# A transformer layer on eight cores: set-up without drains, early loads without waits, projection tiles among gate/up tiles, and a last tile in halves

## The chip, the cores and the metric

The kernel runs on the eight cores of one Trainium2 chip, each on its own 2,048 of the 16,384 tokens, with no exchange between cores. Time is device time in microseconds of the slowest core. Below, PE is TensorE (matmuls), DVE is VectorE, ACT is ScalarE, POOL is GpSimd, and SP is the sync engine, which here only issues DMAs.

## The reference

One layer in post-norm form: windowed attention (16 query heads, one shared key/value head of 64, windows of 256 tokens), then a gated feed-forward block with int8 weights, each followed by adding its input and a layer norm.

```python
q = x @ q_w.T                      # 1024 -> 16 heads of 64
k, v = split(x @ kv_w.T)           # one head of 64 each
for each window of 256 tokens and each head:
    o = softmax(q @ k.T / 8) @ v
x = layernorm(x + o @ proj_w.T + proj_b)
h = silu(x @ (w_gate / 127).T) * (x @ (w_up / 127).T)      # 1024 -> 3072
x = layernorm(x + h @ (w_down / 127).T)                    # 3072 -> 1024
```

## The kernel before

A core's 2,048 tokens are four chunks (c = 0 to 3) of 512, and a chunk is four row tiles (t) of 128. Matmuls are in bf16; loads on the POOL queue convert from float32 or int8 on the way.

**Order by hand.** Class `Prog` records every operation in program order with the slots it reads and writes, derives semaphore waits from them, and `replay` gives each engine its list. So each engine works strictly in recorded order, and an instruction that waits holds all that is behind it on its engine. POOL's list has its own arithmetic and all weight loads; SP's has the residual loads (`prefetch_x0`, L493) and the stores. On POOL each operation also waits for the one before it.

**Set-up** (L207 to L249). Three loads (half of X0, the K/V weights, the other half), then `setup_fn` on POOL: constants, two zeroed tiles, a drain (L212), two selects that make the identities, a drain (L219). Behind it POOL issues Q's eight weight loads, X1 and X2. PE runs 110 warm-up matmuls on the identity.

**Prologue.** For each chunk `emit_KV` (8 matmuls of 512 columns, then a transpose of V) and `emit_Q` for eight head pairs (8 matmuls each). Among them the attention of chunk 0 runs in slots (class `Attn`): slot k does the attention transposes of unit k-2 (`emit_AT`, 8 transposes into PSUM bank 7 and a copy by DVE), the scores of unit k, the value product of unit k-3, row maxima on DVE and exponentials on ACT of unit k, and the scaling of unit k-1 on DVE. A chunk has 16 units, 19 slots. `more_loads` (L632) issues X3, the projection weights wp, the bias, the first gate/up weights, the down weights wd and three residual loads after the first nine groups, since X3 goes into X0's buffer. Then projection tiles of chunk 0, the last ones after the attention.

**Projection tile** (`emit_proj`, L507): 16 matmuls, then `emit_ln` (L461): one DVE pass that adds the residual row (with the bias added by POOL, L500) and sums, a mean, a square with sum on ACT, variance and root on POOL (L478, L480), and, deferred by some ticks, the scaling on DVE (L484) and eight transposes on PE into bank 7 with a copy by DVE (L537) into the next chunk's X buffer. A tick is one step of the emission order.

**Chunk loop** (L689 to L718). 24 gate/up tiles (`emit_GU`, L550: 16 matmuls, a tanh on ACT, two DVE passes), with the next chunk's attention slots every 1.5 tiles, then four down tiles (`down_subs`, six steps of 8 matmuls, a layer norm, a store). The rest of the attention is emitted after down tile 0, and the next chunk's projection tiles stand behind down tiles 0, 1, 2 and 2. Three residual buffers (`rb`) rotate between projection and down tiles. The last chunk has neither attention nor projection.

Of the kernel before, what the change touches and what calls it, by code (L numbers as in the profile page):

```python
# [15 lines left out]
DM = 1024  # L16
# [12 lines left out]
NRB = 3  # L29
# [11 lines left out]
class Prog:  # L41
# [67 lines left out]
    def dma(self, body, sem, fn, reads=(), writes=(), note=""):  # L109
        assert body in ("gd", "sd")  # L110
        waits, cred = self._deps(body, reads, writes)
        return self._finish(body, sem, 16, fn, waits, cred, reads, writes, note)
# [26 lines left out]
def build_program():  # L139
# [14 lines left out]
    with ExitStack() as ctx:  # L154
# [3 lines left out]
        wkv_sb = sb("wkvsb", [128, DC, 128], BF16)  # L158
# [6 lines left out]
        vtmp_sb = sb("vtmp", [128, CT], BF16)  # L165
# [3 lines left out]
        junk_sb = sb("junk", [128, DM], BF16)  # L169
# [9 lines left out]
        ln_sb = sb("ln", [128, 4, 4], F32)  # L179
        psall = ctx.enter_context(nc.psum_tensor("ps", [128, 8, 512], F32))  # L180
# [5 lines left out]

        def xbuf(b):
            return X2_v if b == 2 else X_sb[:, b, :, :]
# [12 lines left out]

        CONSTS = [0.0, 1.0, -0.5]
# [4 lines left out]
        def setup_fn(g):  # L207
            for i, cv in enumerate(CONSTS):
                g.memset(cpool[:, i:i + 1], float(cv))
            g.memset(identB[:, :], 0.0)  # L210
            g.memset(identB2[:, :], 0.0)
            g.drain()  # L212
            g.affine_select(out=identB[:, :], in_=identB[:, :],
                            compare_op=ALU.not_equal, fill=1.0, base=0,
                            pattern=[[-1, 128]], channel_multiplier=1)
            g.affine_select(out=identB2[:, :], in_=identB2[:, :],
                            compare_op=ALU.not_equal, fill=1.0, base=-64,
                            pattern=[[-1, 64]], channel_multiplier=1)
            g.drain()  # L219
            return g.nop()  # L220
# [4 lines left out]
        def ld_x(c, b, k0, k1, sem):  # L225
# [3 lines left out]
        XK = {b: tuple(f"X{b}k{k}" for k in range(DC)) for b in range(3)}  # L229

        ld_x(0, 0, 0, 4, "xa")
        ld("wkv", wkv_sb[:, :, :], wkv_d.rearrange("p (k f) -> p k f", k=DC),
           ("wkv",), "ld wkv")
        ld_x(0, 0, 4, 8, "xb")
        P.op("g", setup_fn, writes=("consts", "ident"), note="setup")
        for j in range(NPAIR):
            ld(f"wq{j}", wq_v[:, j, :, :],
               wq_d[j, :, :].rearrange("p (k f) -> p k f", k=DC),
               (f"wq{j}",), f"ld wq{j}")
        ld_x(1, 1, 0, 8, "xc1")  # L240
        ld_x(2, 2, 0, 8, "xc2")

        def warm_fn(t):
            last = None
            for _ in range(110):
# [21 lines left out]
        def tick():  # L267
            clk[0] += 1
# [18 lines left out]
        XB_OF = {0: 0, 1: 1, 2: 2, 3: 0}  # L287

        def emit_KV(c):
# [14 lines left out]
            def vtr():  # L304
# [7 lines left out]
                P.op("t", fn, reads=("vtmp", "ident"), writes=("pb7",), note=f"VT c{c}")  # L312
# [140 lines left out]
        rb_ctr = [0]  # L453

        def next_rb():
            rb_ctr[0] += 1
            return rb_ctr[0] % NRB

        ln_ctr = [0]

        def emit_ln(pb, in1, in1_slot, rb, scale, note):  # L461
# [12 lines left out]
            P.op("c", lambda s: s.activation(junk_sb[:, :], r, AF.Square,  # L474
                                             bias=st(1), accum_out=st(2)),
                 reads=(f"rb{rb}", f"lnb{lp}"), writes=("junk", f"lnc{lp}"),
# [14 lines left out]
        rb_of = {}  # L491

        def prefetch_x0(c, t, after=()):  # L493
            rb = next_rb()
            rb_of[(c, t)] = rb
            row0 = c * CT + t * 128
            P.dma("sd", f"rb{rb}", lambda s: s.dma_start(
                rb_sb[:, rb, :], xtm_d[row0:row0 + 128, :]),
                reads=after, writes=(f"rb{rb}",), note=f"x0 c{c}t{t}")
            P.op("g", lambda g: g.tensor_tensor(rb_sb[:, rb, :], rb_sb[:, rb, :],  # L500
# [6 lines left out]
        def emit_proj(c, t, d_out=3, d_tr=4):  # L507
            pb, rb = next_pair(), rb_of[(c, t)]
# [11 lines left out]
            out = emit_ln(pb, rb_sb[:, rb, :], f"rb{rb}", rb, 1.0, f"LN1 c{c}t{t}")  # L520
            xi = x2_slot(c, t)
# [54 lines left out]
        def down_subs(c, t):  # L576
# [19 lines left out]
            def epi():  # L596
                rb, xi = next_rb(), x2_slot(c, t)
                row0 = c * CT + t * 128
                out = emit_ln(pb, x2s_sb[:, xi, :], f"x2s{xi}", rb, FS,
# [11 lines left out]
        st = [0.0]  # L611

        def paced(att, items, first, per):
            nxt = first
            for i, f in enumerate(items):
                f()
                tick()
                while att is not None and not att.done() and i >= nxt:
                    att.slot()
                    nxt += per  # L620

        def drain(att):
            while att is not None and not att.done():
                att.slot()
# [7 lines left out]
        def more_loads():  # L632
            ld_x(3, 0, 0, 8, "xa")
            for h in range(2):
                ld(f"wp{h}", wp_sb[:, 4 * h:4 * h + 4, :], wp_d[:, 4 * h:4 * h + 4, :],
                   (f"wp{h}",), "ld wp")
            ld("brep", brep_sb[:, :], brep_d[:, :], ("brep",), "ld brep")
            for gm in range(NWGU):
                ld_wgu(gm)
            for h in range(3):  # L640
                ld(f"wd{h}", wd_sb[:, 8 * h:8 * h + 8, :], wd_d[:, 8 * h:8 * h + 8, :],
                   (f"wd{h}",), "ld wd")
            for t in range(NRB):
                prefetch_x0(0, t, ("wp1",))
        att = Attn(0, (0, 2))
        dense = list(pro)
        seq = []
        for i, f in enumerate(dense):
            seq.append(f)
            if i == 8:  # L650
                seq.append(more_loads)
# [130 lines left out]
```

How the kernel before makes its waits and increments, by code:

```python
            def body(eng):  # L126
                for (btag, fn, waits, sem, amt, note) in self.ops:
                    if btag not in tags:
                        continue
                    for (s, val) in waits:
                        eng.wait_ge(semh[s], val)
                    last = fn(eng)
                    assert last is not None, f"op {note} returned no instruction"
                    last.then_inc(semh[sem], amt)
# [595 lines left out]
            def sync_body(eng):  # L730
                mk(("sd",))(eng)
                for i in range(NRB):
                    eng.wait_ge(semh[f"rb{i}"], P.cnt[f"rb{i}"])
```

## Time and profile before

| | us |
|---|---|
| three runs: median (lowest, highest) | 808.71 (808.34, 839.53) |
| the profiled execution | 806.39 |
| span of its slowest core, core 6 (others from 802.3) | 804.8 |
| busy on that core: PE, DVE, ACT, POOL | 721.8, 402.8, 250.7, 125.8 |

The span runs from the first to the last instruction of a core; the execution's own time is a little longer. PE's busy time is that of matmuls that overlap, so a busy PE need not be at its peak. Weight loads into PE stand apart and overlap its matmuls. The granted clock is given as a share of PE's full 2.4 GHz.

### The profile page before, as it was taken

Reading aid. Unit: us, or ns where it says so; the run is one execution under the profiler, and the core shown is the slowest. Engines: PE = TensorE matmul, PEld = TensorE weight load, DVE = VectorE, ACT = ScalarE, POOL = GpSimd, SP = SyncE. Lnnn points to the kernel's source line nnn. Section 1 sums busy time; section 2 is a strip of 40 time slices with the busy share of each in tenths; the row PEclk is TensorE's granted clock in tenths of the full one; section 3 lists DMA queues with packets and bytes.
Section 4 is the critical chain, followed back from the end, with each engine's and each line's share of the span. In section 5 each row is a group of like instructions: output and inputs, shape, how many; then the busy total and the mean of one; then the engine's idle time right before and its main releaser. Section 6 shows DMA issues by size and latency. Waiting matters only on the chain.

```text
span 804.8 us, 11778 instructions; the slowest of 8 cores (802.3 to 804.8 us)
## 1 busy us (share of the span) xinstructions
PE 721.8 (90%) x4048; PEld 341.6 (42%) x4126; DVE 402.8 (50%) x812; ACT 250.7 (31%) x757; POOL 125.8 (16%) x207
## 2 busy tenths in 40 slices
PE   2878888999999997999999979999999979999993
PEld 2434443444444443444444434444444434444441
DVE  0367673467675332577774323777772334344221
ACT  0356442244443120444442112444441112111110
POOL 4020401011111121211120231111111121111000
PEclk9999999999999998999999998999999989999997
DMA  6979710233331121533330211533321114443011
GB/s 101 158 104 307 285 54 1 78 105 132 118 119 53 53 68 37 186 130 122 114 132 1 99 58 55 182 127 115 126 80 53 53 52 158 143 149 127 1 53 53
DMA packets 21370, 83.34 MB, mean 104 GB/s; under 512 B 2368, under 2 KB 2368, under 8 KB 20288
## 3 DMA queue, kind: packets, MB, share of 16 engines
q0 software_dynamic: 16704, 65.81, 27.7%
q1 hardware_dynamic: 4608, 16.78, 6.0%
q8 instruction: 34, 0.56, 0.3%
q14 instruction: 24, 0.20, 0.1%
HBM read 54.53 MB, written 8.39 MB: 78 GB/s over the span
## 4 chain that ended last, share of the span: by engine, by line
PE 47%; DVE 20%; ACT 12%; issue 9%; DMA 8%; POOL 3%; DVEq 0%; SPq 0%; POOLq 0%; ACTq 0%
PE ps L255 44%; ACT eb L361 8%; DVE nm L354 6%; DVE tb L561 5%; DMA rb<-xtm 5%; DVE at L397 3%; DMA wpsb<-wp 3%; DVE rb L466 2%; ACT tb L558 2%; POOL rb L500 1%; PE ps L531 1%; ACT junk L474 1%; PE ps L246 1%; PE ps L390 1%; DVE x2s L484 1%
## 5 line engine op out<-in xcount | busy, mean ns | idle before, releaser
L255 PE MATMUL ps<-xb,wgu_sb 128*128 128x512 bf16 x1496 | 336.3, 379 | 3.1 <-issue 1.4
L255 PEld LDWEIGHTS ps<-xb,wgu_sb 128*128 128x128 bf16 x1536 | 146.5, 98 | 179.7 <-issue 9.0
L255 PE MATMUL ps<-wdres,hbuf 128*128 128x512 bf16 x746 | 174.4, 386 | 1.2
L361 ACT ACTIVATE eb<-ps,nm 128x256 bf16<-128x256 f32 x256 | 118.0, 473 | 133.8 <-DVE rr L371 118.5
L561 DVE SCALAR_TENSOR_TENSOR tb<-tb,ps 128x512 f32<-128x512 f32 x96 | 65.9, 686 | 112.1 <-ACT tb L558 112.1
L255 PEld LDWEIGHTS ps<-wdres,hbuf 128*128 128x128 bf16 x768 | 74.9, 99 | 90.1 <-issue 7.3
L474 ACT ACTIVATE junk<-rb,ln 128x1024 bf16<-128x1024 f32 x32 | 36.7, 1148 | 211.3 <-DVE ln L472 211.3
L545 POOL DMA_DIRECT2D wgu_sb<-wgu x96 | 52.7, 551 | 314.0 <-PE ps L255 200.1
L354 DVE TENSOR_REDUCE nm<-ps 128x4 f32<-128x1024 f32 x64 | 77.8, 1215 | 0.0
L558 ACT ACTIVATE tb<-ps 128x512 f32<-128x512 f32 x96 | 56.1, 603 | 68.7 <-PE ps L255 68.7
L565 DVE SCALAR_TENSOR_TENSOR hbuf<-tb,ps 128x512 bf16<-128x512 f32 x96 | 66.0, 688 | 18.0 <-PE ps L255 10.2
L375 DVE TENSOR_SCALAR eb<-eb,rr 128x256 bf16<-128x256 bf16 x256 | 58.4, 291 | 7.0
L466 DVE SCALAR_TENSOR_TENSOR rb<-ps,x2s 128x1024 f32<-128x1024 f32 x16 | 19.6, 1225 | 82.5 <-PE ps L255 82.5
L255 PE MATMUL ps<-wpsb,qo 128*128 128x512 bf16 x251 | 57.0, 379 | 0.3
L397 DVE COPY at<-ps 128x1024 bf16<-128x1024 bf16 x64 | 43.9, 686 | 20.0 <-PE ps L390 20.0
L415 ACT ACTIVATE qo<-ps 128x256 bf16<-128x256 f32 x64 | 24.6, 384 | 88.9 <-PE ps L255 88.7
L361 ACT ACTIVATION_READ_ACCUMULATOR eb<-ps,nm 128x1 f32 x256 | 52.0, 203 | 0.0
L390 PE MATMUL ps<-identB,eb 128*128 128x128 bf16 x512 | 39.3, 220 | 13.2 <-DVE eb L375 10.7
L255 PE MATMUL ps<-xb,hbuf 128*128 128x512 bf16 x185 | 46.1, 400 | 2.5 <-ACT qo L327 0.9
L500 POOL TENSOR_TENSOR rb<-rb,brep_sb 128x1024 f32<-128x1024 f32 x16 | 37.7, 2354 | 63.8 <-DMA rb<-xtm 59.9
L390 PEld LDWEIGHTS ps<-identB,eb 128*128 128x128 bf16 x512 | 33.0, 98 | 31.5 <-issue 20.6
L478 POOL TENSOR_SCALAR ln<-ln 128x1 f32<-128x1 f32 x32 | 6.1, 192 | 248.6 <-ACT junk L474 248.5
(51 smaller groups left out, 325.6 us busy)
## 6 DMA issues: line engine op xcount, KB each, us to landing
wgu_sb<-wgu POOLq DMA_DIRECT2D x96, 512.0 KB, 3.5
rb<-xtm SPq DMA_DIRECT2D x16, 512.0 KB, 4.7
y<-rb SPq DMA_DIRECT2D x16, 512.0 KB, 3.1
wdres<-wd POOLq DMA_DIRECT2D x3, 2048.0 KB, 38.9
hbuf<-wq POOLq DMA_DIRECT2D x8, 256.0 KB, 7.8
xb<-xfc POOLq DMA_DIRECT2D x2, 1024.0 KB, 14.5
wpsb<-wp POOLq DMA_DIRECT2D x2, 1024.0 KB, 20.0
xb<-xfc POOLq DMA_DIRECT2D x2, 512.0 KB, 8.7
```

The lines of the kernel that those rows point to most:

```text
L255: last = t.matmul(o, l, r, start=st_, stop=sp, tile_position=tpos)
L354: P.op("v", lambda v: v.tensor_reduce(nm_sb[:, par, :], bank2(sb0).rearrange("p a (t u) -> p (a t) u", t=2), AX.X, ALU.max, negate=True), ...
L361: P.op("c", lambda s, x=x, h=h, wt=wt: s.activation(e_sb[:, ep, x, :], bank(sb0 + h)[:, wt * 256:(wt + 1) * 256], AF.Exp, bias=nm_sb[:, pa ...
L375: P.op("v", lambda v, x=x: v.tensor_scalar_mul(e_sb[:, ep, x, :], e_sb[:, ep, x, :], rr_sb[:, par, x:x + 1]), reads=(f"E{ep}_{x}", f"rr{pa ...
L390: last = t.transpose(bankB(7)[:, off:off + 128], e_sb[:, ep, 2 * h + wt, c * 128:(c + 1) * 128], identB[:, :])
L397: P.op("v", lambda v: v.tensor_copy(at_sb[:, ap_, :, :], bankB(7)[:, 0:1024].rearrange("p (x w) -> p x w", x=4)), reads=("pb7",), writes=( ...
L474: P.op("c", lambda s: s.activation(junk_sb[:, :], r, AF.Square, bias=st(1), accum_out=st(2)), reads=(f"rb{rb}", f"lnb{lp}"), writes=("junk ...
L500: P.op("g", lambda g: g.tensor_tensor(rb_sb[:, rb, :], rb_sb[:, rb, :], brep_sb[:, :], ALU.add), reads=(f"rb{rb}", "brep"), writes=(f"rb{r ...
L545: P.dma("gd", f"wgu{q}", lambda g: g.dma_start(wgu_sb[:, q, :, :, :], wgu_d[m, :, :, :].rearrange("p a (k f) -> p a k f", k=DC)), writes=( ...
L558: P.op("c", lambda s: s.activation(tb_sb[:, tb, :], bank(pb)[:, 0:CT], AF.Tanh, scale=0.5 * FS), reads=(f"pb{pb}",), writes=(f"tb{tb}",), ...
L561: P.op("v", lambda v: v.scalar_tensor_tensor(tb_sb[:, tb, :], tb_sb[:, tb, :], 1.0, bank(pb)[:, 0:CT], ALU.add, ALU.mult), reads=(f"pb{pb} ...
L565: P.op("v", lambda v: v.scalar_tensor_tensor(H_v[:, m, :], tb_sb[:, tb, :], 0.5 * FS * FS, bank(pb + 1)[:, 0:CT], ALU.mult, ALU.mult), rea ...
```

## The change

- **Set-up without drains:** constants, zeroed tiles and selects become single recorded operations; an activation on ACT behind the constants brings the table load forward; 56 warm-up matmuls instead of 110.
- **Early loads wait for nothing:** X3 gets a place of its own (in the last third of wd, which is then loaded after the prologue); wp, X3, bias, gate/up and two thirds of wd are issued with the first loads. The K/V weights and the V buffer move into two of the x2s slots; the square's unused output goes into the tile's x2s slot.
- **Four residual buffers:** 0 and 1 for projection tiles (0 to 3 in chunk 0), 2 and 3 for down tiles. Residual load (`ld_x0`) and bias addition (`add_b`) become separate steps.
- **Projection tiles 0 and 1** of the next chunk stand behind gate/up tiles 17 and 20, tiles 2 and 3 behind down tiles 0 and 1; attention slots come every 1.45 positions. A gate/up or projection tile counts as two ticks.
- **The last tile by column halves** (`last_tile`): half 0 is finished up to its square while PE computes half 1; variance from the two halves' sums, the root by ACT's Sqrt, the rest on DVE, two stores, one on SP's and one on ACT's queue.

```diff
-        def setup_fn(g):
+        def consts_fn(g):
...
-            g.memset(identB[:, :], 0.0)
-            g.memset(identB2[:, :], 0.0)
-            g.drain()
...
-            g.drain()
-            return g.nop()
...
+        P.op("g", consts_fn, writes=("consts",), note="consts")
+        P.op("g", lambda g: g.memset(identB[:, :], 0.0), writes=("ident",), note="zero")
+        P.op("g", lambda g: g.memset(identB2[:, :], 0.0), writes=("ident2",), note="zero")
+        P.op("g", lambda g: g.affine_select(
...
+        P.op("c", lambda s: s.activation(cpool[:, 4:5], cpool[:, 0:1], AF.Exp),
+             reads=("consts",), writes=("cpw",), note="table")
+        for j in range(NPAIR):
+            ld_wq(j)
         ld_x(1, 1, 0, 8, "xc1")
         ld_x(2, 2, 0, 8, "xc2")
+        for h in range(2):
+            ld(f"wp{h}", wp_sb[:, 4 * h:4 * h + 4, :], wp_d[:, 4 * h:4 * h + 4, :],
+               (f"wp{h}",), "ld wp")
+        ld_x(3, 3, 0, 8, "xc3")
+        ld("brep", brep_sb[:, :], brep_d[:, :], ("brep",), "ld brep")
...
-            for _ in range(110):
+            for _ in range(56):
...
+        def proj_rb(c, t):
+            return t if c == 0 else t % 2
+
+        def down_rb(c, t):
+            return 2 + t % 2
...
-        def emit_proj(c, t, d_out=3, d_tr=4):
+        def emit_proj(c, t, d_out=3, d_tr=5):
...
+        more_loads()
+        for t in range(NTC):
+            ld_x0(0, t, ("wp1",))
+        per = 1.6
...
+            if i == 16:
+                P.fence(XK[1], xs(1))
+                for t in range(NTC):
+                    add_b(0, t)
...
+        P.fence(XK[3], ("wd2",))
...
+        ld("wd2", wd_sb[:, 16:24, :], wd_d[:, 16:24, :], ("wd2",), "ld wd")
...
+            att = Attn(c + 1, (5,))
+            pos, nxt = [0.0], [0.0]
+
+            def step(w):
+                pos[0] += w
+                while not att.done() and pos[0] > nxt[0]:
+                    att.slot()
+                    nxt[0] += 1.45
+
+            for m in range(HC):
+                emit_GU(c, m)
+                tick(2)
+                step(1.0)
+                if m in (8, 10):
+                    ld_x0(c + 1, (m - 8) // 2)
+                if m in (12, 14):
+                    add_b(c + 1, (m - 12) // 2)
+                if m in (17, 20):
+                    t = 0 if m == 17 else 1
+                    emit_proj(c + 1, t, 3, 5)
+                    tick(2)
+                    step(1.0)
+                    defer(4, lambda t=t: ld_x0(c + 1, t + 2))
+                    defer(9, lambda t=t: add_b(c + 1, t + 2))
+            for t in range(NTC):
+                for f in down_subs(c, t):
+                    f()
+                    tick()
+                    step(0.5)
+                if t == 0:
+                    while not att.done():
+                        att.slot()
+                if t < 2:
+                    emit_proj(c + 1, t + 2)
+                    tick(2)
             flush()
```

The last tile, after the matmuls of each half `n`:

```diff
+                P.op("v", lambda v, n=n: v.scalar_tensor_tensor(
+                    r[:, half(n)], bank(pb + n), FS, x2s_sb[:, xi, half(n)],
+                    ALU.mult, ALU.add, accum_out=st(n)),
...
+                P.op("c", lambda s, n=n: s.activation(
+                    x2d_sb[:, half(n)], r[:, half(n)], AF.Square, bias=st(2),
+                    accum_out=st(3 + n)),
...
+                if n == 0:
+                    P.op("c", lambda s: s.activation(cpool[:, 4:5], cpool[:, 1:2], AF.Sqrt),
+                         reads=("consts",), writes=("cpw",), note="table")
...
+            P.op("c", lambda s: s.activation(st(9), st(8), AF.Sqrt, scale=RN, bias=st(7)),
+                 reads=("lt8", "lt7"), writes=("lt9",), note="last std")
+            P.op("v", lambda v: v.reciprocal(st(10), st(9)),
...
+                P.dma(("sd", "cd")[n], f"last{n}", lambda s, n=n: s.dma_start(
+                    y_d[row0:row0 + 128, half(n)], r[:, half(n)]),
+                    reads=(f"rbh{n}",), note=f"store last {n}")
```

## Rows read from the trace of the kernel before

**Rows 1.** Stretches: us, busy of each engine (instructions), granted clock, DMA share, GB/s.

```profile
0.00:26.24 26.24, 10.83 (x122) 9.69 (x123) 0.69 (x1) 0.28 (x1) 8.17 (x24) 1.00 0.79 109
26.24:146.69 120.45, 101.68 (x635) 47.53 (x645) 72.89 (x158) 54.09 (x173) 18.25 (x23) 0.96 0.56 145
146.69:666.80 520.11, 485.36 (x2731) 228.09 (x2784) 285.39 (x585) 175.95 (x550) 84.05 (x129) 0.98 0.28 95
666.80:791.31 124.51, 123.93 (x566) 56.25 (x575) 41.64 (x64) 19.18 (x32) 14.63 (x29) 1.00 0.31 106
791.31:804.80 13.49, 0.00 (x1) 0.00 (x0) 2.20 (x4) 1.24 (x2) 0.74 (x2) 0.63 0.10 39
```

**Rows 2.** Timeline, PE's transposes that waited: prologue (three), first middle chunk (three).

```profile
100.27 0.61 PE L531 MATMUL ps<-identB,x2s 128*128 128x128 bf16 x8 [1.77 <-DVE x2s L484]
...
101.82 0.96 PE L390 MATMUL ps<-identB,eb 128*128 128x128 bf16 x8 [0.94 <-DVE xb L537]
...
138.94 0.61 PE L531 MATMUL ps<-identB,x2s 128*128 128x128 bf16 x8 [2.81 <-DVE x2s L484]
...
253.22 0.61 PE L390 MATMUL ps<-identB,eb 128*128 128x128 bf16 x8 [1.68 <-DVE eb L375]
...
274.07 0.61 PE L531 MATMUL ps<-identB,x2s 128*128 128x128 bf16 x8 [1.20 <-DVE x2s L484]
...
310.41 0.80 PE L531 MATMUL ps<-identB,x2s 128*128 128x128 bf16 x6 [5.84 <-DVE x2s L484]
```

**Rows 3.** Stretches behind two of those waits, columns as in rows 1.

```profile
138.90:142.90 4.00, 3.96 (x18) 1.78 (x19) 1.41 (x2) 0.34 (x1) 0.74 (x2) 0.57 0.00 0
310.40:313.60 3.20, 3.19 (x14) 1.70 (x15) 1.41 (x2) 0.48 (x2) 0.74 (x2) 0.51 0.02 5
```

**Rows 4.** Line L212, the set-up's drain: duration ns, start us.

```profile
L212 POOLq DRAIN  x1: 11000/11000/11000, 2.5 to 2.5; - x1
```

**Rows 5.** Timeline, set-up: start, us, engine, line, operation, tiles [idle before <-releaser].

```profile
2.80 0.55 POOL L223 DMA_DIRECT2D xb<-xfc  x1
...
13.68 0.29 POOL L213 TENSOR_SCALAR_AFFINE_SELECT identB<-identB 128x128 bf16<-128x128 bf16 x1 [9.94 <-issue]
...
14.40 8.95 PE L246 MATMUL ps<-identB 128*128 128x128 bf16 x110 [14.40 <-POOLq L220]
...
14.79 4.26 POOL L223 DMA_DIRECT2D hbuf<-wq  x8 [0.62 <-issue]
...
25.96 1.28 ACT L299 ACT_TABLE_LOAD   x1 [25.96 <-DVE vtmp L297]
```

**Rows 6.** DMA issues, one each: X0's second half, Q's first and eighth weights; landing.

```profile
xb<-xfc POOLq DMA_DIRECT2D x1, 512.0 KB, 10.5
...
hbuf<-wq POOLq DMA_DIRECT2D x1, 256.0 KB, 3.5
...
hbuf<-wq POOLq DMA_DIRECT2D x1, 256.0 KB, 12.5
```

**Rows 7.** Groups of 512-wide passes: busy us, mean ns, idle before.

```profile
L561 DVE SCALAR_TENSOR_TENSOR tb<-tb,ps 128x512 f32<-128x512 f32 x96 | 65.9, 686 | 112.1 <-ACT tb L558 112.1
...
L558 ACT ACTIVATE tb<-ps 128x512 f32<-128x512 f32 x96 | 56.1, 603 | 68.7 <-PE ps L255 68.7
```

**Rows 8.** Timeline behind the last matmul, two instructions of DVE.

```profile
791.42 1.23 DVE L466 SCALAR_TENSOR_TENSOR rb<-ps,x2s 128x1024 f32<-128x1024 f32 x1 [5.56 <-PE ps L255]
...
792.76 0.15 DVE L472 TENSOR_SCALAR ln<-ln 128x1 f32<-128x1 f32 x1
```

**Rows 9.** Page, part 6: residual loads and stores, us to landing (median).

```profile
rb<-xtm SPq DMA_DIRECT2D x16, 512.0 KB, 4.7
y<-rb SPq DMA_DIRECT2D x16, 512.0 KB, 3.1
```

**Rows 10.** Line L723, the program's end: POOL's drain, ns and start us.

```profile
L723 POOLq DRAIN  x1: 9889/9889/9889, 794.7 to 794.7; - x1
```

**Rows 11.** Line L497, residual loads: landing us, min/median/max.

```profile
DMA to landing us min/median/max: 3.9/4.7/24.2
```

More of the change, by code:

```diff
@@ L28 @@
 NWGU = 4
-NRB = 3
+NRB = 4
 NX2 = 6
@@ L227, in ld_x, with ld_wq @@
                tuple(f"X{b}k{k}" for k in range(k0, k1)), f"ld x{c}")
[L229 to L236, printed above, removed]
+        XK = {b: tuple(f"X{b}k{k}" for k in range(DC)) for b in range(4)}
+        def ld_wq(j):
             ld(f"wq{j}", wq_v[:, j, :, :],
@@ L632, in more_loads, with start_proj @@
         def more_loads():
[L633 to L637, printed above, removed]
             for gm in range(NWGU):
                 ld_wgu(gm)
-            for h in range(3):
+            for h in range(2):
                 ld(f"wd{h}", wd_sb[:, 8 * h:8 * h + 8, :], wd_d[:, 8 * h:8 * h + 8, :],
                    (f"wd{h}",), "ld wd")
-            for t in range(NRB):
-                prefetch_x0(0, t, ("wp1",))
         att = Attn(0, (0, 2))
[L646 to L651, printed above, removed]
-        n_hold = 5
-        head, hold = seq[:-n_hold], seq[-n_hold:]
-        def wait_fence_x1():
-            P.fence(XK[1], xs(1))
-        per = 1.55
+        n_hold = 5
+        head, hold = pro[:-n_hold], pro[-n_hold:]
+        started = 0
+        def start_proj(c, t):
+            emit_proj(c, t)
+            tick()
+        more_loads()
+        for t in range(NTC):
+            ld_x0(0, t, ("wp1",))
+        per = 1.6
         nxt = 2.0
-        started = {"p": 0}
         for i, f in enumerate(head):
@@ L687, in build_program @@
         P.fence(XK[0], xs(0))
+        P.fence(XK[3], ("wd2",))
+        P.fence(("wkv",), ("x2s4",))
+        P.fence(("vtmp",), ("x2s5",))
+        ld("wd2", wd_sb[:, 16:24, :], wd_d[:, 16:24, :], ("wd2",), "ld wd")
         for c in range(NCK):
             last = c == NCK - 1
-            att = None if last else Attn(c + 1, (5,))
-            paced(att, [lambda m=m: emit_GU(c, m) for m in range(HC)], 0, 1.5)
             if last:
-                for t in range(NTC):
+                for m in range(HC):
+                    emit_GU(c, m)
+                    tick(2)
+                for t in range(NTC - 1):
                     for f in down_subs(c, t):
@@ L733, in sync_body @@
                     eng.wait_ge(semh[f"rb{i}"], P.cnt[f"rb{i}"])
+                for n in range(2):
+                    eng.wait_ge(semh[f"last{n}"], P.cnt[f"last{n}"])
             block.sync(sync_body)
```

170 lines of the change are left out of this document (92 added, 78 removed).

## The prediction

> **What bounds the kernel now.** I read three views in this order: busy time by stage, the waits of PE inside each stage, and the ends of the program.
>
> The stages are cut where PE starts a new kind of work [rows 1]. The last one before the tail is the yardstick: 576 matmuls of 512 columns, PE busy 123.93 of 124.51 us, clock 1.00, so 0.216 us a matmul with nothing to gain. The three middle chunks hold 3 x 576 such matmuls (373.2 us), 3 x 64 of the output projection (41.5 us), and 70.7 us of attention and transposes. PE is idle there for 520.11 - 485.36 = 34.8 us. The projection prologue is idle for 18.8 of 120.45 us. The set-up takes 26.24 us, up to the first query group (Q below), and the tail 13.49 us after the last matmul, with PE empty. So PE bounds the middle, and what can be won is its gaps and the two ends.
>
> The gaps have names. In the first middle chunk PE waited 1.68 us for the normalised scores of an attention that was being finished slot on slot, 1.20 us for the normalised rows of projection tile 0, and 5.84 us for those of a later tile [rows 2], whose residual load had come late. After that last wait the granted clock was 0.51 (the lower of its two levels, 1.2 GHz) for 3.2 us of PE work [rows 3]. The other two chunks repeat this. In the prologue the same wait stands twice, 1.77 and 2.81 us [rows 2]; behind the second, the clock was 0.57 over 4.0 us [rows 3].
>
> **Set-up.** POOL's drain began at 2.5 and took 11.0 us [rows 4]. The third load was issued at 2.80 and took 10.5 us [rows 5, 6], so it landed at 13.3 and the drain ended 0.2 later: the drain waits for loads, which the identity does not need. Only then come the selects (13.68), the warm-up (14.40, 8.95 us), the loads of Q's weights (from 14.79) [rows 5] and the first Q group (26.24). Without it POOL is free at 3.35 (third issue plus 0.55), and its five short instructions should give an identity near 5 (estimate). 56 of 110 warm-up matmuls take 8.95 x 56/110 = 4.6 us, or at most all 8.95 if they run at half clock, so they end between 9.6 and 14. The bound becomes the loads: X0 complete at 13.3 as before, then Q's weights, no longer held back. Their first landed at 14.79 + 3.5 = 18.3; the eighth was issued at 18.5 and landed 12.5 later at 31.0 [rows 5, 6], so 1.81 us apiece. The first now lands at 13.3 + 1.8 = 15.1, and the V transpose ahead of Q adds little: Q starts at 15.4, a gain of **10.8 us**. Bounds: a full 3.5 us for that load, and pauses that leave the clock low for some 24 matmuls (0.216 us each, 5.2 us), cut it to about 4; it cannot exceed 11.2. The later loads stay ahead of PE only narrowly: eight Q groups of 1.73 us and four attention slots of some 1.3 (70.7 us over 48 slots and 12 row transposes) want X1 no earlier than 15.4 + 19.0 = 34.4; at 1.81 us per 256 KB it lands at 13.3 + 12 x 1.81 = 35.0. What of that cover is missing, 0.6, lies within the bounds.
>
> **Prologue.** The early table load takes 1.28 us out of the first K eviction [rows 5]; one Q group waited on it, I take 0.9. With four residual buffers all four loads go out once wp1 has landed, and all four bias additions precede the first normalisation on POOL; so the waits of 1.77 and 2.81 us go, and the clock dip behind the second, (1 - 0.57) x 3.96 = 1.7 us. Sum 7.2 us: 120.45 becomes **113.2**. Bounds: 2 (residual loads late, a rival) and 11 (other short waits go too).
>
> **Middle chunks.** Two projection tiles move between gate/up tiles (16 matmuls, 3.46 us each); the other two follow down tiles 0 and 1. All their instructions still run: 64 matmuls, four normalisations, 32 transposes, four loads on SP and four additions on POOL. Gone are the three waits, 1.68 + 1.20 + 5.84 = 8.7, and the dip, half of 3.2 = 1.6: 10.3 us. Back comes this: the transposes of rows 0 and 1 now stand directly ahead of an attention slot (counting positions, slots fall behind gate/up tiles 19 and 22, just where those transposes are issued). Both use PSUM bank 7, so the attention's transposes wait for the copy out of it. The prologue shows that wait at 0.94 us [rows 2]. Here two DVE passes of a gate/up tile, 0.686 us each [rows 7], stand ahead of the copy in DVE's queue: up to 0.94 + 1.37 = 2.3. I take 1.8, nearer the upper end, twice a chunk: 3.6, and 0.3 for slots every 1.45 instead of 1.5 tiles. Net 6.4 us a chunk, three times 19.2: 520.11 becomes **500.9**. Bounds: 2.2 a chunk (both collisions at 2.3 and each with a dip of 1.6) to 10.3.
>
> What else moves there is covered. The chain behind a projection (1.23 us of DVE [rows 8], square, variance, root, scaling) has two gate/up tiles, 6.9 us, before PE wants its rows. On POOL the additions and variances stand ahead of weight loads, which are issued three tiles (10.4 us) ahead. SP's residual loads are issued four tiles (13.8 us) before the addition that waits for them and land in 4.7 us [rows 9]. The third down-weight load, moved behind the prologue because X3 lies in its place, has the whole gate/up stage; POOL issues it before the chunk's weight loads, which wait for the same projections anyway. Buffers that now share space cost nothing, since their next writers come tens of us later.
>
> **Last chunk.** 576 matmuls either way, each with its own weight load: **124.5** us. Column halves only reorder them.
>
> **Tail.** Now: DVE 1.23 from 791.42 [rows 8], then square, variance, root, scaling and a store one after the other; the store takes 3.1 us [rows 9], but the program ends with a drain of POOL that starts at its last instruction, 794.7, and takes 9.9 us [rows 10], to 804.6. After: half 0 hides under half 1's 24 matmuls (5.2 us). Behind the last matmul come a half pass of DVE (0.69) and a half square on ACT (0.60), both as other 512-wide rows [rows 7]; five short steps (sum, root, reciprocal and two more) at 0.15, the 128x1 row [rows 8], plus 0.1 of hand-over, 1.3 (the root has no row; between 0.15 and the 0.60 of a whole ACT pass); two half scalings, 0.9, below the 1.23 row; a store of half the size, 2.6 (between 2 and 3.1); hand-overs 0.3: **6.4**. POOL's last instruction is then that of the tile before, 48 matmuls (10.4 us) earlier, so its drain ends at 804.6 - 10.4 = 794.2, 2.9 after the last matmul, and is covered; without that cover the end would stay at 13.3. Gain 7.1 us, bounds 5 and 8.
>
> On the root the page "ScalarE: Activation LUTs" of the Trainium skill (section "Table sets: the hidden batching unit") speaks against the change: exp and sqrt lie in different table sets, and each change of set costs a load. The kernel hides one such load under half 1. The section does not say whether the square lies in sqrt's set; if not, two more loads stand in the tail, 1.28 us each by our row, and the total below would be 2.6 higher. No row here shows it.
>
> **Sum.** 15.4 + 113.2 + 500.9 + 124.5 + 6.4 = 760.4 us of span, against 804.8. The profiled execution took 806.39, 1.6 more than its span, so 762.0; it was 0.3% quicker than the median of 808.71, which would make it 764 on the scale of the runs. I take 763, between the two.
>
> **Rivals.**
> - *No collisions.* DVE gets to the copy in time: chunks win 10.3 each, 11.7 us more: 751. For: the prologue's 0.94. Against: DVE's queue. Chance 0.15.
> - *Collisions with clock dips.* Each pause at bank 7 also drops the clock for 3.2 us, 1.6 lost; six make 9.6: 773. For: the dip behind the 2.81 us wait. Against: these pauses are shorter. 0.11.
> - *Residual loads starve.* The four loads on SP share the DMA engines with all the early loads; the longest landing is 24.2 us [rows 11] against a median of 4.7. All four additions now stand ahead of the first variance on POOL, and DVE waits for that: half of the 24.2, some 12 us: 775. 0.08.
> - *The set-up is not freed.* If POOL's selects are held by the issued loads themselves and not by the drain, warm-up and Q stay near 24 to 26, and 9 us stay lost: 772. For: nothing ran on POOL in the 11 us. Against: the drain's end at the landing. 0.06.
> - *POOL becomes the bound*, the other side. An addition that waits for its residual load holds the weight loads behind it. The leads are 13.8 + 10.4 = 24.2 us, just the longest landing seen. To eat the 44 us won, each of 12 loads must land 3.7 us later still, at 28 us: 808 or more. Against: the median of 4.7. 0.02.
>
> **Numbers.** The forecast has 0.58; its own range (terms off by a few us, the table loads) is 756 to 771. The range 749 to 779 takes in the first four rivals and leaves out about 0.1. A measurement of this kernel tells about 2% (16 us) from no change, and only several rivals together reach 792. Faster 0.95, same 0.03, slower 0.02.
>
> **What would show it.** Right: no long idle on POOL before the selects, the first Q group near 15; the chunks' waits for normalised rows gone, new waits of the attention's transposes on the copy of 1 to 2.5 us, two a chunk; clock 1.00 through the chunks; the last store's landing and not POOL's drain at the end, 6 to 7 us after the last matmul. Wrong: Q after 20, POOL waiting for residual loads in the chunks, PE waiting for gate/up weights, or more than two table loads on ACT.

## The result, and the profile after it

The changed kernel takes 796.83 us (median of four runs, lowest 795.43) against 809.13 for the kernel before in the same job: a ratio of 0.985, 95% interval [0.984, 0.987]. That is a gain of 12.3 us where 46 were forecast, and outside the range. In several jobs one to three runs, in which the cores of one die ran at a lower clock, stay out of the ratio; the medians given here hold them and move by at most 0.8 us without them.

The stages of the profiled execution, cut as in [rows 1], and two stretches inside the prologue; columns as there.

```profile
0.00:17.01 17.01, 7.76 (x68) 6.15 (x69) 0.69 (x1) 1.84 (x3) 13.65 (x34) 0.97 0.83 116
17.01:146.50 129.49, 108.04 (x646) 49.46 (x645) 75.94 (x158) 52.85 (x172) 12.36 (x12) 0.91 0.52 129
146.50:662.63 516.13, 492.60 (x2785) 228.18 (x2784) 290.75 (x585) 176.59 (x550) 85.86 (x130) 0.98 0.29 99
662.63:787.10 124.47, 124.47 (x577) 56.27 (x575) 42.48 (x67) 21.48 (x36) 14.63 (x29) 1.00 0.32 106
787.10:793.87 6.77, 0.02 (x1) 0.00 (x0) 2.66 (x10) 1.11 (x3) 0.00 (x0) 0.78 0.21 79
16.12:22.95 6.83, 6.24 (x18) 2.34 (x19) 1.33 (x3) 1.19 (x2) 0.00 (x0) 0.50 1.06 159
74.14:80.97 6.83, 5.51 (x28) 2.40 (x29) 3.66 (x9) 2.80 (x10) 0.00 (x0) 0.50 0.70 288
```

| stage, us | before | forecast | after |
|---|---|---|---|
| set-up, to the first Q group | 26.24 | 15.4 | 17.01 |
| prologue, to the first gate/up tile | 120.45 | 113.2 | 129.49 |
| three middle chunks | 520.11 | 500.9 | 516.13 |
| last chunk | 124.51 | 124.5 | 124.47 |
| behind the last matmul | 13.49 | 6.4 | 6.77 |

The two ends came out nearly as forecast. The first gate/up tile stands where it stood (146.50 against 146.69): the prologue gave back all that the set-up had won. The middle gained 4.0 of 19.2 us. The granted clock of the prologue fell from 0.96 to 0.91. Over 129.49 us that is up to 11.7 us lost to the clock against up to 4.8 before, an estimate that counts stretches in which PE waits anyway; so it can be most of the 9 us by which the prologue grew.

**Set-up.** The timeline of PE at the start (start, us, engine, line, operation, tiles, idle before):

```profile
4.78 5.42 PE L261 MATMUL ps<-identB 128*128 128x128 bf16 x56 [4.78 <-POOL identB L238]
10.86 1.02 PE L270 MATMUL ps<-xb,x2s 128*128 128x512 bf16 x4 [0.66 <-DMA x2s<-wkv]
14.73 1.02 PE L270 MATMUL ps<-xb,x2s 128*128 128x512 bf16 x4 [2.85 <-DMA xb<-xfc]
...
17.01 6.54 PE L270 MATMUL ps<-xb,hbuf 128*128 128x512 bf16 x16
```

The identity is there at 4.78 instead of 14.40 [rows 5], and the bound is a load, as forecast, but X0's second half (14.7 us, reckoned at 13.3) and not Q's first weights: behind it stand four key/value matmuls, the copy of V and its transposes, and Q waits for nothing more. The warm-up ends at 10.2, PE waits for that load, and Q's first 16 matmuls run at half clock: 6.54 us where 3.63 would do.

**The prologue's new waits**, and two of the middle, in PE's timeline:

```profile
67.87 0.61 PE L405 MATMUL ps<-identB,eb 128*128 128x128 bf16 x8 [2.42 <-DVE eb L390]
...
74.08 0.34 PE L323 MATMUL ps<-identB,x2s 64*128 64x64 bf16 x4 [3.11 <-DVE x2s L312]
...
87.90 2.72 PE L270 MATMUL ps<-wpsb,qo 128*128 128x512 bf16 x6 [3.81 <-ACT eb L376]
...
240.31 0.61 PE L405 MATMUL ps<-identB,eb 128*128 128x128 bf16 x8 [1.38 <-DVE xb L550]
...
326.75 0.61 PE L270 MATMUL ps<-krep,qo 64*128 64x256 bf16 x4 [2.26 <-ACT eb L376]
```

The wait at 87.90 is that of projection tile 0, which wants banks 2 and 3 of PSUM, the memory that matmuls write to, right behind the slot whose scores lie in them. The waits at 67.87 and 74.08 have their cause on POOL and DVE. First POOL's bias additions, then DVE's passes of the same time:

```profile
62.55 2.35 POOL L514 TENSOR_TENSOR rb<-rb,brep_sb 128x1024 f32<-128x1024 f32 x1 [46.68 <-DMA brep_sb<-brep]
65.10 2.34 POOL L514 TENSOR_TENSOR rb<-rb,brep_sb 128x1024 f32<-128x1024 f32 x1 [0.20 <-POOL rb L514]
```

```profile
61.94 1.22 DVE L369 TENSOR_REDUCE nm<-ps 128x4 f32<-128x1024 f32 x1
...
63.34 4.38 DVE L390 TENSOR_SCALAR eb<-eb,rr 128x256 bf16<-128x256 bf16 x4
67.64 0.68 DVE L346 TENSOR_SCALAR qo<-ps 128x512 bf16<-128x512 f32 x1
```

All four had waited for the bias, whose load was issued behind sixteen others at 12.06 and landed some 50 us later, so they come in one row; two more follow at 67.65 and 70.20. Four scaling passes take 4.38 us together, and the next four, beside the last addition, 2.62; elsewhere 0.87. A pass that reads PSUM (67.64) is not stretched. So a scaling from SBUF (a core's main on-chip memory) to SBUF seems to stand still while POOL adds. The Trainium skill ("GPSIMD Engine Reference", section "Specifications") says that POOL shares its SBUF interfaces with VectorE and that instructions in a two-port mode or with two SBUF inputs contend; "VectorE: DVE Perf Modes" (section "Why PSUM operands drop a tier") says that a PSUM operand rules such a mode out. The trace agrees with both, and its rows give the size.

**The middle.** The second collision of the first middle chunk, in the timeline of all engines:

```profile
254.41 2.36 POOL L514 TENSOR_TENSOR rb<-rb,brep_sb 128x1024 f32<-128x1024 f32 x1
254.73 2.60 DVE L499 TENSOR_SCALAR x2s<-rb,ln 128x1024 bf16<-128x1024 f32 x1
...
258.91 0.68 DVE L574 SCALAR_TENSOR_TENSOR tb<-tb,ps 128x512 f32<-128x512 f32 x1
259.69 0.69 DVE L578 SCALAR_TENSOR_TENSOR hbuf<-tb,ps 128x512 bf16<-128x512 f32 x1
260.30 0.68 DVE L550 COPY xb<-ps 128x1024 bf16<-128x1024 bf16 x1
...
261.13 0.61 PE L405 MATMUL ps<-identB,eb 128*128 128x128 bf16 x8 [2.45 <-DVE xb L550]
```

The addition makes the row scaling last 2.60 us, so everything behind it on DVE is late; the row transposes start 0.47 us late, at 258.08, and the attention's transposes wait for their copy, behind the two gate/up passes, exactly in the order forecast.

**The tail.** POOL's end drain (line L796: ns, start), then the timeline behind the last matmul:

```profile
L796 POOLq DRAIN  x1: 9896/9896/9896, 780.2 to 780.2; - x1
```

```profile
787.22 0.69 DVE L644 SCALAR_TENSOR_TENSOR rb<-ps,x2s 128x512 f32<-128x512 f32 x1 [4.22 <-PE ps L270]
...
789.24 0.29 ACT L672 ACTIVATE lt<-lt 128x1 f32<-128x1 f32 x1 [0.41 <-DVE lt L670]
...
790.99 0.38 ACTq L681 DMA_DIRECT2D y<-rb  x1
```

The drain still takes 9.9 us [rows 10] but starts at 780.2 and ends at 790.1, ahead of the last store. There are two table loads in all, at 3.62 and 783.93, so the square does not call for a third.

### The profile page after: what moved, and what is told of

It reads as the page before. It is cut to its first block, busy times and chain, and to the rows that moved or that the text cites. A ratio compares the mean times of both kernels' runs of the same rounds, so it can differ in the third digit from the quotient of the medians.

```text
span 793.9 us, 11730 instructions; the slowest of 8 cores (788.4 to 793.9 us)
## 1 busy us (share of the span) xinstructions
PE 732.9 (92%) x4072; PEld 340.1 (43%) x4072; DVE 412.5 (52%) x821; ACT 253.9 (32%) x763; POOL 126.5 (16%) x205
## 4 chain that ended last, share of the span: by engine, by line
PE 62%; DVE 18%; ACT 10%; issue 7%; DMA 1%; DVEq 0%; POOL 0%; ACTq 0%; POOLq 0%
PE ps L270 60%; ACT eb L376 7%; DVE nm L369 5%; DVE tb L574 4%; DVE at L412 3%; PE ps L405 2%; ACT tb L571 2%; DMA xb<-xfc 1%; DVE x2s L499 1%; DVE eb L390 1%; DVE rb L481 1%; DVE xb L550 1%; PE ps L544 1%; DVE rr L386 0%; DVE hbuf L578 0%
## 5 line engine op out<-in xcount | busy, mean ns | idle before, releaser
L270 PE MATMUL ps<-xb,wgu_sb 128*128 128x512 bf16 x1536 | 348.4, 385 | 0.0
L270 PEld LDWEIGHTS ps<-xb,wgu_sb 128*128 128x128 bf16 x1536 | 148.2, 99 | 185.8 <-issue 20.1
L270 PE MATMUL ps<-wdres,hbuf 128*128 128x512 bf16 x832 | 184.2, 380 | 0.0
L270 PEld LDWEIGHTS ps<-wdres,hbuf 128*128 128x128 bf16 x832 | 80.7, 98 | 96.8 <-issue 2.0
L489 ACT ACTIVATE x2s<-rb,ln 128x1024 bf16<-128x1024 f32 x31 | 35.6, 1148 | 184.5 <-DVE ln L487 184.5
L578 DVE SCALAR_TENSOR_TENSOR hbuf<-tb,ps 128x512 bf16<-128x512 f32 x96 | 66.0, 688 | 18.6 <-PE ps L270 11.3
L390 DVE TENSOR_SCALAR eb<-eb,rr 128x256 bf16<-128x256 bf16 x256 | 61.3, 302 | 6.8
L270 PE MATMUL ps<-wpsb,qo 128*128 128x512 bf16 x256 | 59.4, 387 | 4.4 <-ACT eb L376 3.8
L270 PEld LDWEIGHTS ps<-wpsb,qo 128*128 128x128 bf16 x256 | 24.8, 99 | 35.7 <-issue 8.3
```

The source lines that it names most:

```text
L270: last = t.matmul(o, l, r, start=st_, stop=sp, tile_position=tpos)
L390: P.op("v", lambda v, x=x: v.tensor_scalar_mul(e_sb[:, ep, x, :], e_sb[:, ep, x, :], rr_sb[:, par, x:x + 1]), reads=(f"E{ep}_{x}", f"rr{pa ...
L489: P.op("c", lambda s: s.activation(x2s_sb[:, xi, :], r, AF.Square, bias=st(1), accum_out=st(2)), reads=(f"rb{rb}", f"lnb{lp}"), writes=(f" ...
L578: P.op("v", lambda v: v.scalar_tensor_tensor(H_v[:, m, :], tb_sb[:, tb, :], 0.5 * FS * FS, bank(pb + 1)[:, 0:CT], ALU.mult, ALU.mult), rea ...
```

## The experiments

All were timed against the kernel before, whose median was 809.0 to 809.5 us in every job, so medians can be compared. "Changed" is the changed kernel, 796.8 us. The smallest gains against it, a5 and a6, are clear of the spread but not by much: their slowest run lies 1.1 us below its fastest.

| run | edit | median us | ratio to before, 95% |
|---|---|---|---|
| a1_x2t_late | changed, row transposes away from slots | 782.1 | 0.967 [0.964, 0.969] |
| a2_no_bias | changed, no additions | 782.5 | 0.968 [0.966, 0.970] |
| a3_pair | changed, other bank pair | 787.7 | 0.974 [0.972, 0.976] |
| a4_slots | changed, second slot later | 811.3 | 1.003 [1.001, 1.004] |
| a5_warm110 | changed, 110 warm-up matmuls | 793.5 | 0.982 [0.980, 0.983] |
| a6_spread | changed, prologue additions apart | 793.3 | 0.981 [0.979, 0.983] |
| b1_setup | before, new set-up alone | 800.5 | 0.991 [0.988, 0.993] |
| b2_tail | before, last tile by halves alone | 801.3 | 0.991 [0.990, 0.993] |
| c1_all | changed, a1 + a3 + a5 + a6 | 769.5 | 0.952 [0.950, 0.954] |
| c2_add_late | c1, later additions in chunks | 773.2 | 0.957 [0.955, 0.960] |
| c3_slots | c2, slots spaced anew | 771.1 | 0.954 [0.952, 0.956] |
| c4_slots_only | c1, slots spaced anew | 769.3 | 0.950 [0.949, 0.952] |

### The two ends alone

b1_setup is the kernel before with the new set-up code; b2_tail is the kernel before with `last_tile` for the last tile.

> The kernel before with the drain-free set-up alone (single recorded operations, early table load, 56 warm-up matmuls); its later loads, residual loads, chunks and tail are as they were. Theory A (the set-up's gain is real and was eaten by the prologue's new costs: four additions back to back, a projection tile that wants banks still held, a start at half clock): here only the half clock can come, so of the 9 us that Q starts earlier 5 to 9 arrive at the end: 800 to 804 us against 809. Theory B (whatever starts earlier waits later for the loads of X1, X2 and wp): the first gate/up tile stays at 146 to 147 us, 808 to 809.

> The kernel before with the last tile by column halves alone. Theory A (the old end was POOL's drain of 9.9 us behind the last variance; with POOL's last instruction a tile earlier the store's landing ends the program): from the last matmul to the end 6.4 to 6.8 us instead of 13.5, the drain ends 2 to 3 us behind the last matmul: 802 us against 809. Theory B (the drain begins only when the last down matmuls or stores are done, whatever POOL did last): 13 us stay, 808 to 809.

Both gained: 8.5 and 7.7 us. The first, in PE's timeline:

```profile
4.77 5.77 PE L249 MATMUL ps<-identB 128*128 128x128 bf16 x56 [4.77 <-POOL identB L229]
...
17.78 6.52 PE L258 MATMUL ps<-xb,hbuf 128*128 128x512 bf16 x16
```

Q starts at 17.78 instead of 26.24, at half clock too, and the first gate/up tile at 140.29 instead of 146.69: the old prologue keeps 6.4 of the 8.5 us that the set-up gives. The second, its end drain (line L789):

```profile
L789 POOLq DRAIN  x1: 9892/9892/9892, 785.5 to 785.5; - x1
```

It ends at 795.4, 2.9 us behind the last matmul (792.45) and covered; the span ends 6.7 us behind it. So theory A holds in both, and the ends are worth 16.2 us. The changed kernel gained 12.3: if the two ends add, its other parts, forecast at 26 us of gain, cost about 4.

### Row transposes away from the slots

```diff
-                    emit_proj(c + 1, t, 3, 5)
+                    emit_proj(c + 1, t, 3, 10 if t == 0 else 8)
```

> The changed kernel with one edit: in the middle chunks the eight transposes of the normalised rows of projection tiles 0 and 1 are recorded five and three ticks later, so that they come behind the attention slot and not directly ahead of it. Theory A (bank 7): in the changed kernel the attention's transposes behind those rows wait 1.4 to 1.6 us (tile 0) and 2.4 to 2.6 us (tile 1) in each of three chunks, and the clock is at its lower level for 3.4 to 6.8 us behind, half of it lost. Without the collision 3 x (1.5 + 2.5 + 1.7 to 3.4) = 17 to 22 us go; some of it may come back as the same wait at another slot, so I expect 777 to 785 us instead of 796.8. Theory B (the attention's own chain of DVE and ACT sets how fast slots can follow each other): the wait moves on to the scores or transposes of the next slot, the sum of PE's waits a chunk stays, and the time stays within 3 us of 796.8.

It took 14.8 us off. In the profiled execution the middle chunks take 500.2 us instead of 516.1, and on that core the clock never falls in them (columns as in the stages above). Two of PE's rows in the first chunk follow:

```profile
146.92:647.14 500.22, 483.41 (x2786) 225.73 (x2785) 290.05 (x585) 176.10 (x550) 85.62 (x130) 1.00 0.30 102
```

```profile
251.86 0.61 PE L405 MATMUL ps<-identB,eb 128*128 128x128 bf16 x8
...
257.68 0.61 PE L405 MATMUL ps<-identB,eb 128*128 128x128 bf16 x8 [1.31 <-DVE eb L390]
```

No attention transpose waits for the rows' copy (L550) any more. What is left at that place is 1.31 us a chunk for normalised scores, behind a row scaling that still takes 2.59 us beside the addition. Theory A: the collision at bank 7, with the lower clock behind it, cost the middle 15.9 us.

### The additions on POOL

```diff
     def add_b(c, t):
-        rb = proj_rb(c, t)
-        P.op("g", lambda g: g.tensor_tensor(...)
+        return
```

> The changed kernel without the addition of the projection bias: POOL's 128x1024 addition onto each of 16 residual rows is left out, everything else stands. Theory A (POOL and DVE get in each other's way): DVE's scaling passes beside those additions, four of which took 4.38 us and four 2.62 us each instead of 0.88, return to 0.88; with them PE's waits of 2.42 and 3.11 us and half of the 6.8 us at the lower clock behind them go: 9 us from the prologue (from the first Q group to the first gate/up tile 129.5 becomes 120 to 122), and up to 0.6 us a chunk: 786 to 789 us. Theory B (those passes were slow because of what ACT or PE did at the same time): they stay long, and the time stays within 2 us of 796.8. Theory C (the additions delayed POOL's other work, not DVE): the passes stay long, yet PE's waits for normalised rows shrink.

It took 14.3 us off, and every scaling pass was back at its usual length, as in this row of DVE:

```profile
64.30 0.88 DVE L390 TENSOR_SCALAR eb<-eb,rr 128x256 bf16<-128x256 bf16 x4
```

So theory A holds as to the mechanism, and its places were wrong: the chunks gained 10.6 us (505.6 instead of 516.1) and the prologue's end came only 2.7 us earlier (3.9 by the medians of the eight cores). There PE's wait of 2.42 us was gone and that of 3.11 was 1.52, but behind this shorter one the clock was at its lower level just as long (0.50 from 71.6 to 78.4), so it falls there without the additions too. In the chunks the wait for the rows' copy fell from 2.45 to 1.28 us, and behind none of these waits did the clock of that core fall. a1 and a2 thus shorten the same stall, so their gains should not add; no run has both.

```diff
-                for t in range(NTC):
-                    add_b(0, t)
+                add_b(0, 0)
+            if i == 19:
+                add_b(0, 1, ("Q0_4",))
...
```

(and so for tiles 2 and 3, behind Q groups 4 and 7 of chunk 2)

> The changed kernel with the prologue's four bias additions kept but set apart in time: the first as soon as the bias has landed, the others each behind a Q group of chunk 2 (groups 0, 4 and 7). Theory A (an addition on POOL stretches whatever DVE pass stands beside it, so four back to back hit two attention units in a row): single additions still stretch one pass each by 1.5 to 2 us, but the waits of 2.42 and 3.11 us shrink to about 1 us each and the lower clock at 74 to 81 us goes: 3 + 3.4 = 6 us, 791 us. Theory B (every addition costs the same wherever it stands): the same waits come back at three other places, 795 to 798.

It took 3.5 us off by medians, 5.0 between the profiled executions. POOL's first addition and a DVE pass in it and the scaling behind it:

```profile
63.39 2.35 POOL L514 TENSOR_TENSOR rb<-rb,brep_sb 128x1024 f32<-128x1024 f32 x1 [47.55 <-DMA brep_sb<-brep]
```

```profile
64.92 0.68 DVE L412 COPY at<-ps 128x1024 bf16<-128x1024 bf16 x1
...
66.93 0.87 DVE L390 TENSOR_SCALAR eb<-eb,rr 128x256 bf16<-128x256 bf16 x4
```

This addition met only passes that read PSUM, and none was stretched; of the other three, one stretched a group of four scalings, to 1.21 us. That is less than theory A expected, since it reckoned 1.5 to 2 us for each. The first gate/up tile starts 3.8 us earlier by the medians of the eight cores. The lower clock at 74 to 81 only moved to 79 to 86, around the wait for the bank pair, which a6 left in place.

### Bank pair and warm-up

a3: `pair_ctr = [1]` instead of `[0]`. a5: `range(110)` instead of `range(56)`.

> The changed kernel with the rotation of PSUM bank pairs begun one step further, so that projection tile 0 of the prologue writes banks 0 and 1 and not 2 and 3, which the scores of the slot just before it hold. Theory A: PE's wait of 3.81 us for ACT's exponentials ahead of that tile goes, with half of the 3.4 us at the lower clock behind it: 5.5 us, 791.3 us. Theory B (the slot behind it wants the other pair and waits for the projection's pass on DVE instead, or the same 3.8 us stand ahead of the next scores): nothing to 2 us, 795 to 797.

> The changed kernel with 110 warm-up matmuls instead of 56. In the changed kernel the 56 end at 10.2 us, PE waits 2.85 us for the second half of X0, and from 16.12 to 22.95 the clock is at its lower level, just where the first Q groups stand; 110 should fill the time up to about 14. Theory A (the clock fell for the idle time that the shorter warm-up left): the lower level at 16 to 23 us goes, worth half of it, 3.4 us: 793.4 us instead of 796.8. Theory B (it fell for the waits behind the first key/value group, 1.1 us for the copy of V and the like): it stays, and the time is 796 to 798.

a3 took 9.1 us off, more than theory A's 5.5. PE's row of the tile shows no wait:

```profile
83.61 3.63 PE L270 MATMUL ps<-wpsb,qo 128*128 128x512 bf16 x16
```

The two spells at the lower clock behind it (at 87.8 and 118.5, 3.4 us each) are gone as well, and the first gate/up tile starts at 139.95. Of the 9.1, 6.5 lie in the prologue (7.4 by the medians of the eight cores). The rest lies in the chunks, where the edit only exchanges the two pairs: two spells at the lower clock there instead of five, and why is not shown. a5 took 3.3 us off, as theory A said:

```profile
4.77 8.62 PE L261 MATMUL ps<-identB 128*128 128x128 bf16 x110 [4.77 <-POOL identB L238]
...
17.07 3.63 PE L270 MATMUL ps<-xb,hbuf 128*128 128x512 bf16 x16
```

Q starts no earlier, but its first 16 matmuls take 3.63 us instead of 6.54.

### The second slot later

```diff
-                    nxt[0] += 1.45
+                    nxt[0] += 2.0 if att.k == 1 else 1.42
```

> The changed kernel with the attention's second slot of each middle chunk one gate/up tile later and the further ones every 1.42 instead of 1.45 positions, so that the last ones fall where they did. Theory A: in chunks 1 and 2 the second slot's scores waited 2.3 to 2.4 us for ACT's exponentials, with the clock at its lower level for 3.4 us behind; both go, 2 x (2.4 + 1.7) = 8 us: 789 us. Theory B (slots 1.42 apart are no longer slow enough for the attention's chain, so the waits come back at another slot): within 2 us of 796.8.

Neither theory foresaw this: it lost 14.5 us. The scores' wait of 2.26 us did go, but slot 13 moved from behind the projection tile to one gate/up tile ahead of slot 14, and the first collision grew. ACT, DVE and PE there (core 5, whose die ran at the higher clock; the slowest core shows the same wait):

```profile
239.75 0.48 ACT L376 ACTIVATE eb<-ps,nm 128x256 bf16<-128x256 f32 x1
...
240.20 0.61 ACT L571 ACTIVATE tb<-ps 128x512 f32<-128x512 f32 x1
```

```profile
240.91 0.69 DVE L574 SCALAR_TENSOR_TENSOR tb<-tb,ps 128x512 f32<-128x512 f32 x1 [1.55 <-ACT tb L571]
...
242.30 0.68 DVE L550 COPY xb<-ps 128x1024 bf16<-128x1024 bf16 x1
```

```profile
243.13 1.01 PE L405 MATMUL ps<-identB,eb 128*128 128x128 bf16 x8 [3.96 <-DVE xb L550]
```

Slot 13's four exponentials now stand ahead of the gate/up tile's tanh on ACT; DVE's gate pass waits 1.55 us for that tanh, the rows' copy stands behind it, and PE waits 3.96 us instead of 1.38, with the clock at its lower level for 6.8 us behind. The collision is the same and only its length is larger. But only part of the 14.5 us is that wait. Core 5's die spans 794.8 to 801.2 us, some 5 above the changed kernel's cores (788.4 to 793.9). The other die spans 806.0 to 808.8, and on its core 1 the clock is at its lower level for 6.8 us behind each of the six collisions, where on core 5 it is so behind four of them, once for 6.8 us and three times for 3.4. Each of the eleven runs has cores of both lengths, and the slowest sets the time.

### Four edits together, and three attempts at more

> The changed kernel with four of the single edits together: row transposes away from the attention slots, projection tile 0 of the prologue on the other bank pair, bias additions of the prologue set apart, 110 warm-up matmuls. One by one they took 14.7, 9.1, 3.5 and 3.3 us off 796.8. Theory A (four separate costs): they add, 796.8 - 30.6 = 766 us, from the first Q group to the first gate/up tile some 113 to 115 us and 166 to 167 us a middle chunk. Theory B (several of them are one and the same stall or lower clock seen in two ways, as the second and third middle chunk gained in more than one of the runs): 770 to 780 us.

769.5 us, 4.8% faster than before and 3.4% faster than the change: the edits add to 27.3 of the 30.6 us, between the theories. Its stages on the slowest core (columns as above):

```profile
17.55:137.02 119.47, 104.07 (x634) 49.19 (x646) 71.09 (x156) 52.53 (x171) 12.36 (x12) 0.93 0.56 139
137.02:638.68 501.66, 479.78 (x2735) 225.84 (x2786) 290.05 (x586) 176.07 (x550) 85.53 (x130) 1.00 0.29 101
638.68:762.74 124.06, 123.42 (x563) 56.07 (x573) 42.30 (x67) 21.48 (x36) 14.56 (x29) 1.00 0.31 106
762.74:769.46 6.72, 0.00 (x0) 0.00 (x0) 2.66 (x10) 1.11 (x3) 0.00 (x0) 0.70 0.22 79
```

The middle is near the forecast's 500.9, the tail too. The prologue is still 6 us above 113.2 on this core, with a clock of 0.93, which is up to 8 us; on the seven others it takes 115.0 to 117.7.

> The kernel with the four edits, and in the middle chunks the bias additions of tiles 2 and 3 recorded three ticks later, so that POOL's 2.36 us no longer stand beside DVE's scaling of tile 0's rows, which took 2.59 instead of 0.81 us and after which PE waited 1.3 to 1.5 us for normalised scores. Theory A: that wait goes, 3 x 1.5 = 4 us. Theory B: the addition now stretches another pass and a wait of the same size comes at another place, within 1.5 us of the kernel with the four edits.

> As the one before, and the attention's second slot one gate/up tile later, the others every 1.41 positions, so that slots 11 to 18 keep the gaps to the projection tiles that they have now (in an earlier run a similar shift moved slot 13 to a tile behind slot 14 and that slot's transposes waited 4.1 to 4.5 us). Theory A: the scores' wait of 2.4 us at the start of chunks 1 and 2 goes with nothing in its place, 4.8 us and perhaps a lower clock behind. Theory B: attention's own chain makes up for it elsewhere, within 1.5 us.

> The kernel with the four edits and the attention slots of the middle chunks re-spaced (second slot one gate/up tile later, the others every 1.41 positions), with the bias additions where the changed kernel has them. The late additions had cost 3.7 us (773.2 against 769.5) and the spacing had taken 2.1 us off that (771.1). Theory A (the two edits don't touch each other): 769.5 - 2.1 = 767.4 us. Theory B (the spacing only made up for waits that the late additions had brought, at the same slots): 769 to 771 us.

c2 was 3.7 us slower: POOL had no other work before the addition, so it ran right behind two weight loads and now covered the row scaling from end to end:

```profile
241.45 2.37 POOL L514 TENSOR_TENSOR rb<-rb,brep_sb 128x1024 f32<-128x1024 f32 x1
```

```profile
241.25 3.13 DVE L499 TENSOR_SCALAR x2s<-rb,ln 128x1024 bf16<-128x1024 f32 x1
```

3.13 us is the pass's usual 0.81 plus 2.32, the addition's length: the miss is the clearest sight of the mechanism. c3 won back 2.1 us where theory A said 4.8: the scores' wait went and smaller ones (0.9 us for normalised scores in the same chunks, 1.2 in the first) came. c4 equals c1 within their spread (769.3, 769.5), so the new spacing gains nothing of its own: theory B, although the clock falls on no core in c4's middle chunks and on six of eight in c1's. The slowest core of c1 is one of the two on which it doesn't.

## Why the prediction was wrong

- **Set-up, right in mechanism.** The drain waited for the loads: on the eight cores of the kernel before it took 10.5 to 11.7 us, in step with the third load (10.1 to 11.3), and the second drain, with no load on its way, took 0.47. Without it Q starts 9.2 us earlier (forecast 10.8). The half clock at Q's start lay within the bounds, but I took none of it; a5 prices it at 3.3 us.
- **Tail, right:** 6.77 against 6.4, drain covered, two table loads, root 0.29 us. b2 shows it alone, 7.7 us.
- **Last chunk, right:** 124.47.
- **Prologue, wrong; this is half of the miss** (16.3 of 33.5 us of span). The waits of [rows 2] for normalised rows that were to go did go, but two things that I costed at nothing were not. First, "all four bias additions precede the first normalisation on POOL": I looked at who waits for POOL, not at what DVE does while POOL adds. The trace of before held a warning that I didn't use: at 89.49 four scaling passes took 2.97 us, beside one addition, where others take 0.87 (rows below). Second, the projection tile starts one step earlier and the slots are spaced anew; I did not follow which PSUM pair it then meets. a3 prices that at 6.5 us in the prologue, a6 the crowding of the additions at 3.5. With a5's warm-up they take 10.0 of the 16.3 us off in c1; the other 6.3 have no run of their own, and only the clock of 0.93 is known of them.
- **Middle chunks, nearly the same share** (15.2 us). The place of the collision, its order behind two gate/up passes and its number were as forecast, and the mean of the two waits (1.38 and 2.45, mean 1.9) is the 1.8 that I took. Three terms were missing. The clock: the rival with the clock dips, at 0.11, was the truth, and its price was too low, since 3.4 to 6.8 us at half clock followed such waits. The additions: they make the second wait longer. And a wait of 2.26 us at the second slot of two chunks, where the attention's row maxima and exponentials queue behind the layer norm of the last down tile. a1, which removes the collisions alone, brings the middle to 500.2. That this is close to the forecast's 500.9 is luck: 10.8 us of the forecast were for the collisions, and without them its sum gives 490. What a1 still has, and the sum did not, are waits of the attention: 6.6 us for normalised scores (5.9 before, of which 5.0 were to go) and 10.2 for exponentials (4.8 before). So "gone are the three waits" failed for the 1.68 us of each chunk: as much stands at other slots.
- **The other rivals** did not come: the selects were not held, and POOL was not the bound. POOL did wait for a residual load in each chunk (10.4 us in all), which the prediction named as a sign of being wrong, but PE never waited for weights, so no cost of it shows.

The warning in the trace of before, DVE's passes and POOL's addition:

```profile
89.49 2.97 DVE L375 TENSOR_SCALAR eb<-eb,rr 128x256 bf16<-128x256 bf16 x4
```

```profile
89.77 2.41 POOL L500 TENSOR_TENSOR rb<-rb,brep_sb 128x1024 f32<-128x1024 f32 x1 [3.83 <-DMA rb<-xtm]
```

What stays open is when a short pause lowers the clock. In c1 PE waited 2.25 to 2.26 us for scores at the same place of the second chunk on all eight cores. The stretch behind that wait on core 0 (where it ends at 312.87) and then on core 2 (309.82):

```profile
312.87:316.87 4.00, 3.95 (x20) 1.59 (x20) 3.35 (x8) 1.19 (x5) 0.00 (x0) 1.00 1.08 419
```

```profile
310.40:314.00 3.60, 3.60 (x10) 1.29 (x9) 3.33 (x8) 1.02 (x5) 0.00 (x0) 0.53 1.10 339
```

One ran on at 1.00, the other at 0.53; of the eight cores, five fell and three did not. No run here tells them apart, so a pause of that size can only be priced with both ends.

## What to carry to other kernels

Price a moved step by what its neighbours on the other engines do in that very stretch: the PSUM pair it asks for, the copies it queues behind, and the passes of DVE that POOL's arithmetic would hold. A pause of 2.3 us on PE can cost nearly as much again by the clock behind it (3.4 us at half clock, so 1.7). Try the parts of a change alone: two of these gave 16 us, the others together took about 4 away, and four edits of a line or a few each turned that loss into a gain of some 23. And when a stage comes out at its forecast, check its terms: the middle did so in a1 with the term for the collisions gone.

## What the runs showed of the hardware

- A scaling on DVE from SBUF to SBUF makes no headway while POOL adds two 128x1024 float32 tiles: 0.81 us became 3.13 (c2), 2.59 (a1), and passes of 0.28 became up to 2.43 (the changed kernel); without the additions (a2) none took over 0.82 and 0.29. Copies and reductions out of PSUM beside the same additions kept 0.68 and 1.22 us (a6, the changed kernel).
- POOL's drain at the end of the program takes 9.89 to 9.90 us wherever it starts (794.7, 780.2 and 785.5 in before, changed and b2); it costs only what sticks out behind the last store.
- Twenty loads issued together on POOL's queue landed in order of issue, from 15.9 to 80.8 us, the bias 50 us after its issue (the changed kernel).
- Waits of PE of 2.3 to 2.5 us were followed by half clock on some cores and not on others (c1: behind the same wait of 2.25 us, five of eight).
